# First batch of a layer kernel: a new order of its opening on all engines

## The edit

On VectorE the rotation of tile 2 goes ahead of the first low plane, the hidden item 1 and the low weights of the values go ahead of the bound, the clear of the PSUM bank goes to the very start, and the root of the second batch's variance goes to GpSimd. ScalarE spreads the value bias (before: VectorE), loads its Exp table early, and finishes hidden items 0 and 2 only. GpSimd makes its low planes of the projection weights 2 and 3 after the first low hidden items. SyncE stores the planes in another order, loads the first ring part before it stores the shift, and takes over the query part that ScalarE issued. TensorE makes the bias product after turn 3 instead of turn 7.

```diff
@@ -184,8 +184,8 @@
 
 
 
-FIRST_TURNS, ON_SCALAR = 12, 3
-WARM_UP, NORMS_BEHIND, BIAS_BEHIND = 24, 5, 7
+FIRST_TURNS = 12
+WARM_UP, NORMS_BEHIND, BIAS_BEHIND = 24, 5, 3
 VALUES_FIRST = {(0, 0): (0, 0), (0, 1): (0, 1), (0, 3): (1, 0), (0, 4): (1, 1), (1, 0): (2, 0), (1, 1): (2, 1),
                 (1, 3): (3, 0), (1, 4): (3, 1)}
 TAKE_V_FIRST = {(0, 3): (0,), (1, 0): (1,), (1, 3): (2,), (1, 4): (3,)}
@@ -414,7 +414,7 @@
 
             return halves_before(b, again) + g - (1 if final else 0)
 
-        FIRST_PARTS_Q, FIRST_PARTS_K = ((0, 0), (1, 0)), ((0, 0), (1, 1), (2, 0))
+        FIRST_PARTS_Q, FIRST_PARTS_K = ((0, 0), (1, 0), (2, 1)), ((0, 0), (1, 1), (2, 0))
 
         def first_ring(eng, dst, is_k, part, lo):
 
@@ -557,17 +557,18 @@
             def opening():
                 alone(sp, xT_ps, 4)
                 sp.dma_start(xn[:, :, :], rows(x, 1)).then_inc(x_in, 16)
-                for u, lo in ((0, 0), (0, 1), (1, 0), (1, 1), (2, 0), (2, 1), (3, 0), (3, 1)):
+                for u, lo in ((0, 0), (1, 0), (0, 1), (2, 0), (1, 1), (3, 0), (2, 1), (3, 1)):
                     first_store(u, lo)
                 for u in range(2):
                     alone(sp, first_out[u], 2 * 16)
                     sp.sem_inc(planes_out[u], 2 * 16)
-                alone(sp, shift_used, 1)
-                store_shift(0, shift_out)
                 for s in planes_out:
                     alone(sp, s, 4 * 16)
                 sp.wait_ge(cleared, 4)
-                for part, lo in FIRST_PARTS_Q:
+                first_ring(sp, q_ring, 0, *FIRST_PARTS_Q[0])
+                alone(sp, shift_used, 1)
+                store_shift(0, shift_out)
+                for part, lo in FIRST_PARTS_Q[1:]:
                     first_ring(sp, q_ring, 0, part, lo)
                 alone(sp, shift_out, NG * 16)
                 sp.dma_start(q_ring[6:P:64, 0, :, :].bitcast(F32), shift_dram[0, :, 0:2, :]).then_inc(ring_in[0], 16)
@@ -702,7 +703,7 @@
 
             def root(xb):
 
-                base = (xb - 2) * LN_OPS
+                base = (xb - 1) * LN_OPS
                 pool.wait_ge(var_done, xb + 1)
                 chained(pool.tensor_tensor(ln_a[:, :], var[:, :], neg_half[:, :], ALU.pow))
                 pool.wait_ge(ln_step, base + 1)
@@ -760,12 +761,17 @@
                 low_proj(0)
                 sum_qk(0, 0, first_rot, first_rot_b)
                 sum_qk(0, 1, first_rot, first_rot_b)
+                sum_qk(0, 2, first_rot, first_rot_b)
                 low_proj(1)
-                sum_qk(0, 2, first_rot, first_rot_b)
+                h_low(0, 0)
+                h_low(0, 1)
+                h_low(0, 2)
                 low_proj(2)
-                h_low(0, 0)
                 low_proj(3)
-                for i in range(1, NFT):
+                for i in range(3, 5):
+                    h_low(0, i)
+                root(1)
+                for i in range(5, NFT):
                     h_low(0, i)
 
             def interval(b, att, last, more, norm, final=False, again=False):
@@ -889,10 +895,18 @@
             def first_hidden(i):
 
                 sq, hi = h_sq[i % HB][:, :], h_hi[i % HB][:, :]
+                act.wait_ge(h_hi_done, i)
                 act.wait_ge(relu_done, i + 1)
                 act.activation(sq, sq, ACT.Square).then_inc(sq_h, 1)
                 act.wait_ge(sq_h, i + 1)
                 act.activation(hi, sq, ACT.Copy).then_inc(h_hi_done, 1)
+
+            def replicate_bias():
+                act.wait_ge(bias_in, 16 * 2)
+                act.wait_ge(consts_done, 1)
+                for k in range(KD):
+                    act.activation(bv_rep[:, k, :], ident, ACT.Identity, bias=bv_sb[:, k:k + 1], scale=0.0
+                                   ).then_inc(bias_rep, 1)
 
             def load_table(function):
 
@@ -912,33 +926,30 @@
                 high_weight(2)
                 high_weight(3)
                 high_weight(1)
+                load_table(ACT.Exp)
+                replicate_bias()
                 first_plane(0)
                 first_square(0)
                 first_plane(1)
                 first_square(1)
+                first_plane(2)
                 first_rectify(0)
                 first_hidden(0)
-                first_plane(2)
+                first_plane(3)
+                first_rectify(1)
                 first_square(2)
-                first_plane(3)
                 first_square(3)
-                first_rectify(1)
-                first_hidden(1)
                 first_rectify(2)
                 first_hidden(2)
-                first_rectify(3)
-                first_rectify(4)
+                for i in range(3, 5):
+                    first_rectify(i)
                 for s in planes_out:
                     act.wait_ge(s, 4 * 16)
                 act.wait_ge(cleared, 4)
                 for part, lo in FIRST_PARTS_K:
                     first_ring(act, k_ring, 1, part, lo)
-                first_rectify(5)
-                first_ring(act, q_ring, 0, 2, 1)
-                root_of_variance(1)
-                first_rectify(6)
-                first_rectify(7)
-                load_table(ACT.Exp)
+                for i in range(5, NFT):
+                    first_rectify(i)
 
             def interval(b, att, last, more, norm, final=False, again=False):
                 nb = b + 1
@@ -995,12 +1006,6 @@
                 dve.tensor_scalar(neg_bqk[:, :], bqk_sb[:, :], -1.0, None, ALU.mult).then_inc(consts_done, 1)
                 dve.memset(gap[:, :], 0.0).then_inc(gap_clear, 1)
 
-            def replicate_bias():
-                dve.wait_ge(bias_in, 16 * 2)
-                for k in range(KD):
-                    dve.tensor_scalar(bv_rep[:, k, :], ident, 0.0, bv_sb[:, k:k + 1], ALU.mult, ALU.add
-                                      ).then_inc(bias_rep, 1)
-
             def whole_bias():
                 dve.wait_ge(bias_ps, 1)
                 dve.tensor_tensor(bo_sb[:, :], bo_sb[:, :], bias_bank, ALU.add).then_inc(bias_done, 1)
@@ -1183,6 +1188,11 @@
                 dve.tensor_tensor(sq, sq, sq, ALU.mult).then_inc(sq_h, 1)
                 dve.wait_ge(sq_h, item + i + 1)
                 dve.tensor_copy(hi, sq).then_inc(h_hi_done, 1)
+
+            def first_activate(i):
+
+                dve.wait_ge(h_hi_done, i)
+                activate_h(0, i)
 
             def spikes(half, added, a, s, biased=None):
 
@@ -1232,33 +1242,32 @@
                 low_fc(1)
                 dve.wait_ge(table_in, 16)
                 dve.wait_ge(consts_done, 2)
-                for u in range(4):
+                for u in range(2):
                     first_rotate(u, 0)
                     first_rotate(u, 1)
-                    if u in (1, 2):
-                        first_low(u - 1)
+                first_rotate(2, 0)
+                first_rotate(2, 1)
+                first_low(0)
+                first_rotate(3, 0)
+                first_rotate(3, 1)
                 first_sum(3)
+                first_low(1)
                 first_low(2)
                 first_low(3)
-                bound(0, first_norm_bank)
-                replicate_bias()
-                dve.memset(pv_bank, 0.0).then_inc(cleared, 1)
-                dve.wait_ge(h_hi_done, ON_SCALAR)
-                activate_h(0, 3)
+                first_activate(1)
                 low_weight(1)
                 whole_bias()
+                bound(0, first_norm_bank)
+                first_activate(3)
+                first_activate(4)
                 for t in range(NT):
                     statistics(1, t)
                 variance(1)
-                activate_h(0, 4)
-                first_root(1)
-                activate_h(0, 5)
+                first_activate(5)
+                first_activate(6)
                 take_y(ITEMS_OF_GROUP, 0)
-                activate_h(0, 6)
-                for t in range(0, 4):
-                    normalise(1, t)
-                activate_h(0, 7)
-                for t in range(4, NT):
+                first_activate(7)
+                for t in range(NT):
                     normalise(1, t)
 
             def interval(b, att, last, more, norm, final=False, again=False):
@@ -1348,6 +1357,7 @@
                 for n in range(4):
                     finish(b, n, end_bank)
 
+            dve.memset(pv_bank, 0.0).then_inc(cleared, 1)
             dve.memset(q_ring[:, :, :, :].bitcast(F32), 0.0).then_inc(cleared, 1)
 
             opening()
@@ -1709,6 +1719,7 @@
                     if t == NORMS_BEHIND:
                         norms(0, first_norm_bank, first_squares)
                     if t == BIAS_BEHIND:
+                        pe.wait_ge(rot_done, 4)
                         pe.wait_ge(wo_in, 16)
                         pe.wait_ge(bias_rep, KD)
                         split_product(bias_bank, [(bv_rep[:, k, :], wo_sb[:, k, :]) for k in range(KD)]
```

## The program it belongs to

```python
# x: (16, 1024, 256) f32, 16 heads of 16, hidden width 1024
xn = layernorm(x)
Q, K, V = rope(xn @ Wq.T + bq), rope(xn @ Wk.T + bk), xn @ Wv.T + bv     # per head
att = softmax(causal(Q @ K.T / 4)) @ V
a = concat(att) @ Wo.T + bo
h = square(relu(xn @ W_fc.T))
y = h @ W_proj.T
mem = 0
for _ in range(5):
    reset = mem > 1
    mem = 0.9 * mem + y - reset
    spk += mem > 1
out = x + a + spk / 5
```

## The kernel as it stood

| | |
|---|---|
| time, median of 3 | 2150.78 us |
| profiled execution, its own time | 2146.84 us |
| its span | 2145.1 us |
| mean granted TensorE clock | 0.997 |
| TensorE busy | 2094.0 us (98%) |
| VectorE busy | 1382.9 us (64%) |
| ScalarE busy | 1447.3 us (67%) |
| GpSimd busy | 1104.3 us (51%) |
| TensorE busy in 0 to 20, 20 to 40, 40 to 60 us | 11.51, 15.87, 14.85 us |
| DMA share in the same stretches | 0.93, 0.39, 0.76 |

### Its profile

How to read it: one execution, slowest core, us unless ns; L and a number is a source line. 1 busy time by engine, 2 the same in 40 slices (tenths; PEclk the granted TensorE clock), 3 DMA queues, 4 the chain that set the end, 5 groups by cost and what they waited for, 6 DMA issues and landing times.

```text
span 2145.1 us, 67763 instructions
## 1 busy us (share of the span) xinstructions
PE 2094.0 (98%) x25532; PEld 1516.6 (71%) x25532; DVE 1382.9 (64%) x2141; ACT 1447.3 (67%) x1684; POOL 1104.3 (51%) x1064
## 2 busy tenths in 40 slices
PE   7899999999999999999999999999999999999998
PEld 6667676777767777676776767777677776777665
DVE  8476575766757566585765757667575665856544
ACT  4666667676676766767666676766767667676674
POOL 5464463645546355464544636456364554645442
PEclk9999999999999999999999999999999999999999
DMA  6454536445364553645535354453645536455343
GB/s 223 118 154 99 184 101 176 125 121 182 91 179 121 136 175 87 194 116 146 160 97 184 102 169 132 121 182 89 174 122 140 170 88 193 117 145 162 82 129 104
DMA packets 169730, 299.68 MB, mean 140 GB/s; under 512 B 25096, under 2 KB 114888, under 8 KB 157064
## 3 DMA queue, kind: packets, MB, share of 16 engines
q1 hardware_dynamic: 169224, 294.76, 48.0%
q10 hardware_dynamic: 256, 1.05, 0.2%
HBM read 174.63 MB, written 103.25 MB: 130 GB/s over the span
## 4 chain that ended last, share of the span: by engine, by line
PE 75%; DMA 6%; issue 4%; DVE 4%; SPq 4%; ACT 4%; POOL 1%; ACTq 0%; DVEq 0%; POOLq 0%
PE pair L1455 20%; PE pair L1684 20%; PE pair L1667 11%; PE pair L1464 8%; PE pair L1433 6%; PE pair L1447 4%; ACT probs L877 4%; PE pair L1381 3%; SPq L469 3%; DMA qk_dram<-rot_b 3%; DMA recip_rows<-recip_dram 2%; PE pair L1399 1%; DVE rot_b L1103 1%; PE pair L1622 1%; DMA acc_dram<-rs 1%
## 5 line engine op out<-in xcount | busy, mean ns | idle before, releaser
L877 ACT ACTIVATE probs<-pair 128x1024 f32<-128x1024 f32 x1152 | 1140.3, 1028 | 506.3 <-PE pair L1667 503.4
L747 POOL TENSOR_TENSOR h_lo<-h_sq,h_hi 128x512 fp32r<-128x512 f32 x256 | 409.5, 1600 | 455.1 <-DVE h_hi L1185 454.4
L1464 PE MATMUL pair<-wproj_hi,h_hi 64*128 64x256 f32 x2048 | 591.3, 289 | 0.0
L1464 PE MATMUL pair<-wproj_hi,h_lo 64*128 64x256 f32 x2048 | 573.5, 280 | 0.0
L1464 PE MATMUL pair<-wproj_lo,h_hi 64*128 64x256 f32 x2048 | 572.8, 280 | 0.0
L755 POOL TENSOR_SCALAR_AFFINE_SELECT probs<-probs 128x512 f32<-128x512 f32 x512 | 376.3, 753 | 360.0 <-ACT probs L877 360.0
L1455 PE MATMUL pair<-xT_hi,wfc_hi 64*128 64x256 f32 x2048 | 549.0, 288 | 12.0 <-POOL h_lo L747 7.5
L1684 PE MATMUL pair<-probs,v_sb 128*17 128x512 f32 (+3 forms) x6144 | 545.9, 488 | 0.9 <-ACT probs L877 0.9
L1455 PE MATMUL pair<-xT_lo,wfc_hi 64*128 64x256 f32 x2048 | 534.2, 280 | 0.0
L1455 PE MATMUL pair<-xT_hi,wfc_lo 64*128 64x256 f32 x2048 | 533.5, 279 | 0.0
L1667 PE MATMUL pair<-q_ring,k_ring 64*128 64x512 f32 (+3 forms) x3072 | 443.7, 355 | 15.2 <-ACT probs L877 5.2
(11 more groups left out here) (128 smaller groups left out, 2920.9 us busy)
## 6 DMA issues: line engine op xcount, KB each, us to landing
q_ring<-qk_dram SPq DMA_DIRECT2D x382, 128.0 KB
k_ring<-qk_dram SPq DMA_DIRECT2D x378, 128.0 KB
qk_dram<-planes SPq DMA_DIRECT2D x62, 512.0 KB, 2.9
qk_dram<-rot_b SPq DMA_DIRECT2D x62, 512.0 KB, 4.0
xn<-in_x SPq DMA_DIRECT2D x16, 1024.0 KB, 5.6
rs<-in_x SPq DMA_DIRECT2D x64, 256.0 KB, 2.8
acc_dram<-rs SPq DMA_DIRECT2D x64, 256.0 KB, 2.5
attn<-numer SPq DMA_DIRECT2D x256, 64.0 KB, 2.3
```

Source lines behind the costliest of these rows:

```text
L747: pool.tensor_tensor(h_lo[i % HB][:, :], h_sq[i % HB][:, :], h_hi[i % HB][:, :].bitcast(F32), ALU.subtract).then_inc(h_lo_done, 1)
L877: act.activation(probs[BUFFER[n]][:, 2 * pr:2 * pr + 2, :], pair[m % NSLOT][:, :, :], ACT.Exp, scale=SCALE).then_inc(exp_done, 1)
L1464: return pe.matmul(proj_bank[:, t * D:(t + 1) * D], h[rows, a * T2 + t * P:a * T2 + (t + 1) * P], w[rows, f, :], start=i % ITEMS_OF_GROUP ...
```

## Forecast, written ahead of the run

TensorE was taken to set the end over most of the span, the change acting only up to the first scores. Terms -8, -2 and 0.5 back, about 9.5 us, gave 2141.5 us, 8 times in 10 between 2136.5 and 2147.5.

## Measured

The kernel needs nearly the same time, 0.43% less.

The changed kernel takes 2141.38 us (median of 5, 2139.52 to 2143.41) against 2150.78 us; the ratio of the two is 0.9957, 95% interval 0.9946 to 0.9968, so 7 to 12 us faster. Its profiled execution spans 2139.7 us. That is only 5.4 us under the profiled execution of before: single executions of one kernel differ by several us, so the timed ratios decide on totals, and the profiles on where time goes in the opening.

The account below looks back on a forecast made before the run.

Parts of the forecast that it names:

- 8 us at the first scores: End of the first batch's opening: first scores start near 52.5 instead of 60.59 us, 8 us gained.
- 2 us from the clock: Stretch around the first scores: without the 5.09 us wait the clock falls less, an estimated 2 us more.
- 0.5 us back: Very start of VectorE: the PSUM bank's memset moved to the front costs about 0.5 us there.
- the last rectification: End of the hidden items: TensorE's last six turns keep pace less the 1.1 us bias product; it falls near 51.5.
- The release of the loads: First ring load: it waits only for plane stores, which land near 41, and the key loads leave then.
- The ring as what holds the first scores back: Before the first scores: keys wait behind VectorE's memset, the last query part behind a rectification; after the change, whole at 50 to 53.
- VectorE's rotation of tile 2 ahead of the first low plane: VectorE in the opening: rotating tile 2 first finishes the low planes about 4 us before 41.46.
- GpSimd's first low hidden item: TensorE's 3.29 us wait: the item comes about 3 us earlier with two low weights behind it; bias product fills the hole.
- The rival for a slower kernel: ScalarE's third hidden item and the shift wait for VectorE; past 54, first scores at 62, kernel 2153 us; slower 0.03.

## Review

### Why the prediction was right, and where it was not

The main cause of the 9.2 us (2150.78 x (1 - 0.9957)) is the new order of the compute engines in the opening, the second batch's root on GpSimd included. With that order alone, the release of the ring loads as before, the kernel is timed at 0.9962 of before (8.2 us); with the ring release alone at 0.9988 (2.6 us). At the norms of the second batch the profiles show 5.9 and 4.6 us for the two and 5.5 and 5.8 us for both together, so they overlap. Within the order, the times single out the root: with the root and the Exp table back in their old places the gain fell to 3.4 us (0.9984, interval 0.9975 to 0.9993, against 0.9946 to 0.9970 in the two timings of the changed kernel). How it acts on the time is only in part shown, as said at the end of this section. A turn, below, is one of TensorE's 12 rounds through the hidden layer of the first batch, counted from 0; the ring is the set of query, key and shift loads that the first scores wait for.

- The time: 2141.5 us forecast, 2141.38 measured. That the number is this close is luck: two terms were wrong and one was missing, and they cancel. The forecast was 8 us at the first scores, 2 us from the clock and 0.5 us back. Measured were 6.5 to 7.1 us at the first scores, nothing from the clock behind them, and some 3 us that were not in the sum.
- First scores near 52.5, 8 us gained. They came at 53.49 and, in a second profile, at 54.13: 6.5 to 7.1 us (5.9 at the least, against the second profile of the kernel before). The mechanism held; both chains ended about a microsecond late, the last rectification at 52.57 instead of 51.5, and the ring, forecast whole at 50 to 53, just before the first scores.
- The release of the loads is the mis-sized term behind that. Forecast was that the plane stores land near 41 and the key loads leave then; they left at 43.95. Four stores of 512 KB were issued between 35.11 and 38.83, and the DMA engines carried them at a share of 1.02 until 41.5; but the last store landed only 5.4 us after its issue, and for 2 us of that a share of only 0.07 (23 GB/s), about one of 16 engines, was still at work. In the kernel before the last store took 3.3 us. With the new compute order and the old ring release no such tail followed (share 0.00 from 41.5 to 43.5). The tail stood in both profiles of the changed kernel and in the one with the old root and table, and for 1.5 us in that of the ring release alone, but not in the one with the old rotations; what causes it is open. So 2.1 of the 3.1 us that VectorE gained on the planes (forecast: 4) went to the slower landing. The Trainium skill, DMA: Bandwidth & Descriptors, section "Anatomy of one DMA — SWDGE (gpsimd) path", puts about 2.0 us of fixed cost on a DMA issued by GpSimd, mostly the receipt of the write, plus its bytes; an estimate from it for one store of 512 KB alone is 3.2 us. The stores here are issued by SyncE, and one that ran alone in the kernel before landed in 2.7 us.
- The ring as what holds the first scores back, released late by VectorE's clear and, for its last query part, by a rectification on ScalarE. This was true of the clear in the kernel before and half of the story. (The last query part went out right behind the six key issues, at 52.89 after 52.77; the rectification did not hold it.) With the clear at the start alone the first scores came at 56.82, and what ended the wait was ScalarE's last rectification: in the kernel before the hidden chain ended at 56.17 and the ring at 60.46, 4.3 us apart. And the early clear is hardly needed with the new order, which brings the bound forward: with the ring release undone, first scores at 54.43, and the norms of the second batch at 116.98 against 117.40 and 117.07.
- VectorE's rotation of tile 2 ahead of the first low plane was named rightly as a main lever. With the old order of rotations put back into the changed kernel, VectorE's wait of 2.06 us for ScalarE's first plane and TensorE's hole of 3.16 us came back, the first scores slid to 56.78, and the timed ratio went from 0.9958 to 0.9967; those intervals overlap, so the 3 us are shown by the profile and not by the times. Part of the slide is a coupling: in ScalarE's new order the plane of tile 2 stands ahead of the first hidden item, so a late tile 2 delayed turn 4 to 40.09, past the 38.30 of the kernel before.
- GpSimd's first low hidden item was to come 3 us earlier because two low weights moved behind it. It ended 2.0 us earlier (36.15 instead of 38.15), with turn 4 at 36.30 instead of 38.30. GpSimd was free sooner than that and waited 1.79 us for ScalarE's high plane of the item, so its own order was not enough: in the run with the old rotations GpSimd kept its new order, and turn 4 started at 40.09.
- The clock behind the first scores, 0.58 of full speed in the kernel before, was to fall less, for an estimated 2 us more. This step failed where it was put. From the first scores to the second batch's transposes it took 17.47 us before (60.59 to 78.06) and 17.98 us after (53.49 to 71.47); the clock did fall less (0.52 before and 0.68 after in the 5.4 us behind the first scores), but no time came of it: the second scores followed the first by 3.13 us before (60.59 to 63.72) and by 3.97 and 3.48 us in the two profiles after, where a wait of 1.02 or 0.29 us for VectorE's copy of y is new. The clock did give time back earlier, at a place that was not forecast: turns 4 and 5 took 4.84 us before (38.30 to 43.14, clock low after the hole) and 3.47 us after (36.30 to 39.77).
- Missing from the sum: the second batch's root moved from VectorE and ScalarE to GpSimd. Put back together with the Exp table, it delayed VectorE's copy of y by 1.8 us and cost 2.7 us at the norms of the second batch, 5.6 us by the times. Moved alone in the kernel before, it gave 0.9985 (interval 0.6 to 5.8 us), although the first scores of that profile were 1.3 us later than before.
- The 0.5 us lost at the front by the clear was right in size: the first query product starts at 15.76 instead of 15.17, and at 15.75 to 15.77 in every kernel with the early clear. The measured time of the first scores already holds it, so beside a gain read there it is no term of its own.
- The rival for a slower kernel, keys and shift held past 54, did not occur. ScalarE's third hidden item did wait for VectorE, 1.14 us, but ScalarE was through with its work ahead of the keys at 41.73, and they left at 43.95.

What stays open: the profiles show 5.2 to 5.8 us gained at the second batch's norms (two of either kernel), the times 9. The root is what the runs point to for the other 3 us, since the kernels with it on GpSimd are all timed better than their profiled openings (7.1 against 3.8 us in the run with the old rotations), and those with the ring release or the clear alone worse (2.6 against 4.6, 1.1 against 3.8), but nothing in a profile shows where it acts. Whether it is the root itself or the changed length of the engines' programs was not tried.

### What to carry to other kernels

When two chains end close together ahead of a wait (here a ring of loads and a chain of hidden items, 4.3 us apart), removing the later one gains only the distance to the other; look for what both share, here VectorE waiting 2 us in order for ScalarE while the next rotation was ready. Where loads wait for the last of several stores to land, look past the burst: here the DMA share was down to 0.07 for the last 2 us, and the early clear that was to free the loads had them leave at 43.95, where the old place of the clear, in the same compute order, had them leave at 44.42. And where an opening is 3% of the span, two profiles do not settle a gain of a few us: time it, and compare the same mark in several profiles.

### What the runs showed of the hardware

- VectorE and GpSimd slow each other. In the kernel before:

```profile
26.37 2.31 DVE L1103 TENSOR_TENSOR rot_b<-rot,planes 128x1024 fp32r<-128x1024 f32 x1 [1.98 <-ACT planes L828]
...
31.25 1.21 DVE L1103 TENSOR_TENSOR rot_b<-rot,planes 128x1024 fp32r<-128x1024 f32 x1
```

GpSimd in the same stretch:

```profile
22.84 4.76 POOL L738 TENSOR_TENSOR rot<-rot,rot_b 128x1024 f32<-128x1024 f32 x2
27.57 2.27 POOL L727 TENSOR_TENSOR wproj_lo<-wproj_in,wproj_hi 128x512 fp32r<-128x512 f32 x1
31.40 3.31 POOL L738 TENSOR_TENSOR first_rot<-first_rot,first_rot_b 128x1024 f32<-128x1024 f32 x1 [1.57 <-DVE first_rot_b L1099]
```

The same subtraction takes 2.31 us where it begins during an operation of GpSimd, and 1.21 us where it begins 0.15 us ahead of one; that sum of GpSimd, begun at 31.40, then takes 3.31 us against the 2.38 us of the two before it. The Trainium skill, GPSIMD Engine Reference, section Architecture, has the SBUF ports of GpSimd shared with VectorE; the trace agrees, with these numbers.

- A burst of stores can have a tail: the changed kernel's stores filled the DMA engines (share 1.02, 376 GB/s) from 36.5 to 41.5 us, and then a share of 0.07 moved 23 GB/s for 2 us more; the last store landed at 43.9.

- The last projection of the whole kernel took one of two lengths, by execution: 3.72 us in both profiles of the kernel before, 5.41 us in both of the changed one and in two of the other seven. Before:

```profile
2134.31 3.72 PE L1757 MATMUL pair<-wo_sb,attn 128*128 128x256 f32 x16 [0.58 <-DVE attn L1333]
```

After:

```profile
2127.07 5.41 PE L1768 MATMUL pair<-wo_sb,attn 128*128 128x256 f32 x16 [0.56 <-DVE attn L1342]
```

Nothing in the change touches it. The granted clock was 1.00 in the stretch before (2134.3 to 2138) and 0.69 in the stretch after (2127 to 2132.5), so part of the longer one ran at 1.2 GHz. These 1.7 us are part of why the two spans differ by only 5.4 us.
